# Five first token tiles get places of their own during the weight read, and the constants move to another DMA queue

## The diff under test

`xtile(i)` gives each of the first five tiles 4 KB per partition inside `T1`, seen as float32, and `xfd` gives each a semaphore of its own. Their loads wait for nothing and are issued ahead of w2 chunks 0, 2, 4, 6 and 8, where they stood ahead of chunks 1, 7, 13, 19 and 25. Tiles from 5 on use `xin` as they did, with `xild` counted from tile 5. The nine loads of constants are issued by ScalarE. The order of VectorE's, GpSimd's and TensorE's instructions stays.

```diff
+        xfirst = T1.ap().bitcast(F32)
+        def xtile(i):
+            if startup and i < 5:
+                return xfirst[:, D * i:D * (i + 1)]
+            return xin[:, :]
...
+        xfd = ph.sems("xfd", 5) if startup else []
+        base = 5 if startup else pre
...
+        def landed(i):
+            return xfd[i] if i < len(xfd) else xild
...
                 def load_x(i):
-                    if i > pre:
+                    if i > pre and not (startup and i < 5):
                         sync.wait_ge(q16d.h, q16d.at(i - pre))
                     r = rows_of(i)
-                    sync.dma_start(out=xin[:r, :], in_=xsrc[token0(i):token0(i) + r, :]
-                                   ).then_inc(xild.h, xild.up(16))
+                    sync.dma_start(out=xtile(i)[:r, :], in_=xsrc[token0(i):token0(i) + r, :]
+                                   ).then_inc(landed(i).h, landed(i).up(16))
...
                 if startup:
-                    for dst, s in [(self.ident, self.identd), (self.ident16, self.ident16d),
...
-                        sync.dma_start(out=dst[:], in_=s[:, :]).then_inc(cst.h, cst.up(16))
                     for c in range(NC):
-                        if c % 6 == 1 and c // 6 < 5:
-                            load_x(c // 6)
+                        if c % 2 == 0 and c // 2 < 5:
+                            load_x(c // 2)
                         sync.dma_start(out=big[:, 1024 * c:1024 * (c + 1)],
                                        in_=self.w2d[:, 1024 * c:1024 * (c + 1)]
                                        ).then_inc(ld[c].h, ld[c].up(16))
...
                     if s == 0:
-                        vector.wait_ge(xild.h, xild.at(16 * (i - pre + 1)))
+                        vector.wait_ge(landed(i).h,
+                                       landed(i).at(16 if i < base else 16 * (i - base + 1)))
...
                 if startup:
+                    for dst, src in [(self.ident, self.identd), (self.ident16, self.ident16d),
...
+                        scalar.dma_start(out=dst[:], in_=src[:, :]).then_inc(cst.h, cst.up(16))
                     for i in range(5):
                         for s in (2, 5, 7):
                             ln(i, s)
```

More of the change, by code:

```diff
@@ L342, in _ @@
                 if startup:
-                    for dst, s in [(self.ident, self.identd), (self.ident16, self.ident16d),
-                                   (self.identb, self.identbd), (self.onessb, self.onesd), (self.sel, self.seld),
-                                   (self.neg, self.negd), (self.cw, self.cwd),
-                                   (self.cb, self.cbd), (self.ccsb, self.ccd)]:
-                        sync.dma_start(out=dst[:], in_=s[:, :]).then_inc(cst.h, cst.up(16))
                     for c in range(NC):
-                        if c % 6 == 1 and c // 6 < 5:
-                            load_x(c // 6)
+                        if c % 2 == 0 and c // 2 < 5:
+                            load_x(c // 2)
                         sync.dma_start(out=big[:, 1024 * c:1024 * (c + 1)],
@@ L397, in ln @@
                             vector.bn_stats(sm["bn6"][:r, 6 * j:6 * j + 6],
-                                            xin[:r, 512 * j:512 * (j + 1)]
+                                            xtile(i)[:r, 512 * j:512 * (j + 1)]
                                             ).then_inc(vs.h, vs.up())
@@ L408, in ln @@
                         vector.wait_ge(xcd.h, xcd.at(i - pre + 1))
-                        vector.reduce_max(sm["amx"][:r, 0:1], xin[:r, :], axis=AX.X,
+                        vector.reduce_max(sm["amx"][:r, 0:1], xtile(i)[:r, :], axis=AX.X,
                                           apply_absolute_value=True).then_inc(vs.h, vs.up())
@@ L737, in ln @@
                         scalar.wait_ge(bnd.h, bnd.at(i - pre + 1))
-                        scalar.activation(xin[:r, :], xin[:r, :], AF.Identity,
+                        scalar.activation(xtile(i)[:r, :], xtile(i)[:r, :], AF.Identity,
                                           bias=sm["mv"][:r, 0:1], scale=-1.0
@@ L744, in ln @@
                             scalar.wait_ge(ltd.h, ltd.at(i - pre))
-                        scalar.activation(q16[:r, :], xin[:r, :], AF.Identity, bias=1536.0,
+                        scalar.activation(q16[:r, :], xtile(i)[:r, :], AF.Identity, bias=1536.0,
                                           scale=sm["fcol"][:r, 0:1]
@@ L792, in _ @@
                 if startup:
+                    for dst, src in [(self.ident, self.identd), (self.ident16, self.ident16d),
+                                     (self.identb, self.identbd), (self.onessb, self.onesd),
+                                     (self.sel, self.seld), (self.neg, self.negd),
+                                     (self.cw, self.cwd), (self.cb, self.cbd),
+                                     (self.ccsb, self.ccd)]:
+                        scalar.dma_start(out=dst[:], in_=src[:, :]).then_inc(cst.h, cst.up(16))
                     for i in range(5):
```

## What the kernel has to compute

```python
def act_quant(x):
    scale = 127.0 / clip(max(abs(x), axis=-1), 1e-05)
    return clip(round(x * scale), -128, 127) / scale
def weight_quant(w):
    scale = 1.0 / clip(mean(abs(w)), 1e-05)
    return clip(round(w * scale), -1, 1) / scale

def ffn(x, w1, conv_w, conv_b, w2):      # w1 4096x1024, w2 1024x4096
    h = bit_linear(x, w1)
    h = silu(depthwise_conv1d(h, conv_w, conv_b))   # width 3, over tokens
    return bit_linear(h, w2)

x = x + 0.5 * ffn(layernorm(x), ...)
x = x + attention(layernorm(x), ...)     # 16 heads of 64, relative bias
x = x + 0.5 * ffn(layernorm(x), ...)
```

## Baseline

| what | value |
|---|---|
| median of three runs | 3245.66 us |
| profiled execution: its own time / its span | 3244.23 us / 3242.7 us |
| spans of the eight cores | 3227.2 to 3242.7 us |
| TensorE busy | 2817.2 us (87%) |
| ScalarE busy | 2324.0 us (72%) |
| VectorE busy | 2220.9 us (68%) |
| GpSimd busy | 749.1 us (23%) |
| DMA, mean over the span | 81 GB/s |

### One profiled run, no edit

One profiled execution on the slowest core, in us unless ns is written; L12 is line 12 of the kernel. 1 busy time (PEld: TensorE's weight loads), 2 busy tenths in 40 slices (PEclk: granted clock), 3 DMA queues, 4 the chain that ended last, 5 costly groups with the idle time before them and its releaser, 6 DMA issues. The chain is left out here.

```text
span 3242.7 us, 55793 instructions; the slowest of 8 cores (3227.2 to 3242.7 us)
## 1 busy us (share of the span) xinstructions
PE 2817.2 (87%) x14456; PEld 1333.3 (41%) x14456; DVE 2220.9 (68%) x3415; ACT 2324.0 (72%) x3147; POOL 749.1 (23%) x895
## 2 busy tenths in 40 slices
PE   0256899999997999499989999999999997899998
PEld 0034343443443343244444444444444444444443
DVE  4678999999998794232215556666666556999893
ACT  1789767667666572433559999999999994777672
POOL 0011534434434220000011111111111111454220
PEclk9988999999999899799999999999999999999999
DMA  5610021111111101642334434333334332001101
GB/s 184 209 64 20 29 70 47 40 60 57 42 40 45 54 27 62 197 151 75 88 89 128 133 94 107 91 100 101 92 101 102 100 98 76 27 34 40 60 27 65
DMA packets 135516, 261.45 MB, mean 81 GB/s; under 512 B 29096, under 2 KB 63016, under 8 KB 135210
## 3 DMA queue, kind: packets, MB, share of 16 engines
q1 hardware_dynamic: 135210, 257.88, 26.9%
HBM read 202.65 MB, written 55.17 MB: 80 GB/s over the span
## 5 line engine op out<-in xcount | busy, mean ns | idle before, releaser
L1697 ACT ACTIVATE p3et<-p3sc 128x820 bf16<-128x820 f32 (+1 forms) x1056 | 817.2, 889 | 26.6 <-DVE p3sc L1544 17.1
L1603 PE MATMUL p3av<-p3et,p3vx 128*128 128x410 bf16 (+1 forms) x2560 | 655.3, 338 | 35.0 <-DVE p3avs L1433 34.5
L1589 PE MATMUL p3sc<-p3qd,p3kd 128*128 128x410 bf16 (+1 forms) x2560 | 652.0, 336 | 14.0 <-DMA p3qd<-qscr 8.6
L645 PE MATMUL f1psA<-T,f1big 128*128 128x512 fp8e4 x2048 | 489.3, 381 | 12.1 <-ACT f1big L848 8.4
L839 ACT ACTIVATE f1cv<-f1H,cbsb,cwsb 128x512 f32<-128x512 f32 x256 | 208.4, 814 | 240.5 <-DVE f1H L534 233.2
L899 POOL COPY f1small<-f1H 128x2 f32<-128x2 f32 x224 | 231.9, 1035 | 628.2 <-DVE f1H L534 427.8
L1544 DVE TENSOR_TENSOR p3sc<-p3sc,p3strip 128x410 f32<-128x410 f32 (+17 forms) x432 | 201.9, 467 | 248.6 <-PE p3sc L1589 236.3
L1603 PEld LDWEIGHTS p3av<-p3et,p3vx 128*128 128x128 bf16 x2560 | 240.6, 97 | 251.0 <-issue 68.4
L1729 POOL COPY p3vx<-V 128x2048 bf16<-128x2048 bf16 x80 | 151.7, 1896 | 791.3 <-PE p3av L1603 791.1
L1589 PEld LDWEIGHTS p3sc<-p3qd,p3kd 128*128 128x128 bf16 x2560 | 219.0, 97 | 274.6 <-issue 158.6
L645 PEld LDWEIGHTS f1psA<-T,f1big 128*128 128x128 f16 x2048 | 190.1, 97 | 266.6 <-issue 63.2
(11 more groups left out here) (194 smaller groups left out, 4164.9 us busy)
## 6 DMA issues: line engine op xcount, KB each, us to landing
p3kd<-kscr SPq DMA_DIRECT2D x160, 256.0 KB, 4.0
f1big<-w SPq DMA_DIRECT2D x64, 512.0 KB, 6.1
p3strip<-sscr SPq DMA_DIRECT2D x64, 359.0 KB, 5.0
f1big<-x SPq DMA_DIRECT2D x64, 256.0 KB, 4.4
x1s<-f1big SPq DMA_DIRECT2D x64, 256.0 KB, 2.9
p2in<-x1s SPq DMA_DIRECT2D x32, 512.0 KB, 4.8
f1xin<-x SPq DMA_DIRECT2D x31, 512.0 KB
kscr<-p2st SPq DMA_DIRECT2D x64, 128.0 KB, 2.3
```

What stands on the lines that cost most here:

```text
L645: ins = tensor.matmul(ps, yq[:, 512 * c + 128 * k:512 * c + 128 * (k + 1)], T2[:, 1024 * c + 512 * h:1024 * c + 512 * (h + 1)], start=Fals ...
L1589: ins = tensor.matmul(sc[n % 3][:, 512 * i:512 * i + qw], kd[s][:, c:c + 128], qd[s][i][:, 0:qw], start=True, stop=True)
L1603: ins = tensor.matmul(av[:, 0:qw], vx[b % 2][:, 128 * kt:128 * (kt + 1)], et[n % 4][:, QW * i:QW * i + qw], start=(t == 0 and i == 0), sto ...
L1697: scalar.activation(dst, src, AF.Exp).then_inc(expd.h, expd.up())
```

## Forecast, written ahead of the run

VectorE's w2 startup was taken to be bounded by transfers until chunk 8 (28.5 us), then VectorE's own 45 us, plus 2.2 to ScalarE's start: 75.7 instead of 108.9, 33 us less, so 3212 us from 3245.7, range 3203 to 3223.

## Measured

Change in run time: -1.0%.

The changed kernel takes 3213.72 us (median of four runs, 3209.21 to 3214.06) against 3245.41 us (median of four runs of the kernel before), 31.7 us less. The ratio of the runs is 0.9898, with a 95% interval of 0.9882 to 0.9914. The profiled execution took 3214.06 us with a span of 3212.5 us (core 5); the spans of the cores go from 3197.8 to 3212.5 us.

A forecast was written before the change was run, and what follows sets the result against it.

The forecast's parts named there:

- The queue makes the waits, own places remove them: Startup, SyncE's queue: tile loads wait for the previous tile's quantizing, holding chunks; VectorE idles 48.0 us; own places end this.
- five-fold: Startup: the repeated stall of VectorE for chunks behind waiting tile loads, such as 9.54 us until 55.85, removed by own places.
- The transfers get a rate limit, chunk 8 is summed at 28.5 us, and VectorE is busy for 45 us behind it: Startup: at 311 to 321 GB/s chunk 8 can be summed at 28.5 us; VectorE then works until 73.5 us.
- the sum: Startup: 28.5 us to chunk 8, some 45 us of VectorE, 2.2 us to ScalarE's start, making 75.7 us.
- 13 loads of 1.6 us: Startup transfers ahead of chunk 8's sum: about 21 us, plus 3 until data flows, 3 for constants, 1.5 slack.
- Four big tiles and nine chunks must land before the sum of chunk 8: Startup stream: tiles moved ahead of chunk 8 make about 13 x 1.6 = 21 us of transfers before its sum.
- The constants hold the first chunk back by 4 us: Start of SyncE's queue: constant loads delay the first w2 chunk by 4 us; moving them ends that.
- What follows should only slide: After 108.86 us: work paced by ScalarE and later TensorE only moves earlier, by the start's 33 us.
- The forecast gain of 33 us: ScalarE's ternary start moves from 108.9 to 75.7 us, and the time from 3245.7 to about 3212 us.
- The way to end slower, that eight streams at once get less than 174 GB/s each: Startup: memory shared by eight cores keeps VectorE waiting as long or longer, some 3252 us; chance of slower 0.01.

## Review

### Why the prediction was right, and which step of it was off

The main cause of the measured 31.7 us is that SyncE's queue no longer stops. In the kernel before, the load of a token tile waited until the tile before it was quantized, because both used one buffer, and the weight chunks behind it waited as well; VectorE idled 48.0 us for chunks in the first 110 us of the slowest core, 35.8 of them in four stalls. One of these, ahead of the sum at 55.85 us, took 9.54 us; the first wait and the other three stalls, in the kernel before, are these:

```profile
12.36 2.42 DVE L448 TENSOR_REDUCE f1small<-f1big 128x1 f32<-128x1024 f32 x2 [11.06 <-DMA f1big<-w]
...
35.41 2.48 DVE L448 TENSOR_REDUCE f1small<-f1big 128x1 f32<-128x1024 f32 x2 [9.66 <-DMA f1big<-w]
...
75.25 2.51 DVE L448 TENSOR_REDUCE f1small<-f1big 128x1 f32<-128x1024 f32 x2 [8.50 <-DMA f1big<-w]
...
94.27 2.52 DVE L448 TENSOR_REDUCE f1small<-f1big 128x1 f32<-128x1024 f32 x2 [8.09 <-DMA f1big<-w]
```

With a place for each tile VectorE idles 15.8 us for chunks, and ScalarE's first ternary step, which needs the sum over all chunks and is called the step start here, comes at 75.6 instead of 108.9 us on the slowest cores (74.8 instead of 104.6 in the mean of eight), and the mean span shrinks by 30.7 us. With the places alone, and the constants back on SyncE's queue, the step starts at 78.2 us, so the places make 26.4 of the 29.8 us. With chunks held again until a tile is quantized, and all else of the change kept, it starts at 99.7 us.

- **"The queue makes the waits, own places remove them": right, with a second half that was not named.** Freeing only the chunks, with the tiles still in one buffer but loaded from ScalarE's queue, took the step start to 91.9 us and not to 75: VectorE then waited 22.5 us for tiles. Holding only the chunks gave 99.7 us, and both waits 103.2. So the held chunks are the larger wait (24.9 us alone), the tile's round trip through one buffer the smaller (17.1 us), and they lay on top of each other (28.4 us together). The change removes both at once, which is why the forecast came out although it priced them as one. The prediction called the stall five-fold; it was four-fold, as the first tile waits for nothing.
- **"The transfers get a rate limit, chunk 8 is summed at 28.5 us, and VectorE is busy for 45 us behind it": right as a mechanism, with two terms mis-sized.** The sum of chunk 8 started at 30.3 us, 1.8 us late, and VectorE had 43.1 us left behind it (until 73.4), 1.9 us less than said. The two errors cancel, so that ScalarE started at 75.6 where 75.7 stood in the sum; agreement to 0.1 us is luck. The lateness lies ahead of the full stream: 13 loads of 1.6 us leave 9.5 us of the 30.3 where the sum had 7.5, and the core moved only 212, 266 and 297 GB/s in the three windows of 4 us from 4 to 16 us. The rate in the full stream was 315 to 339 GB/s, against the 311 to 321 read before. The Trainium skill, HBM Reference, Specifications, says that two cores share a domain and that each gets about 358 GB/s when both stream; the trace is at 0.88 to 0.95 of it.
- **"Four big tiles and nine chunks must land before the sum of chunk 8": right, but little hangs on it.** With the tiles back at their old positions (places kept) chunk 8 was summed 5 us earlier, at 25.4 us on one core, as three tiles fewer stand ahead of it. The step started only 1.4 us earlier (73.4 against 74.8), with no difference in the mean span (3204.5 against 3204.2); 3 to 5 us had been expected before that run. A stream that carries a tile with every six chunks needs 7 x 1.6 = 11.2 us for six chunks, and VectorE needs 6 x 1.8 = 10.8 us; both are estimates, from 512 KB at some 320 GB/s and from 43.1 us for the last 24 chunks. Spread out, the tiles make the stream about as slow as VectorE, and small waits go on until 60.5 us instead of ending at 30.3. That last wait is ahead of chunk 26, which has all four tiles ahead of it in either order.
- **"The constants hold the first chunk back by 4 us": right at the first chunk, but it reaches the end of the stage only together with the places.** With own places the constants were worth 4.4 us of VectorE's first wait (11.8 against 7.4 on one core) and 3.4 us of the step start (78.2 to 74.8). Moved alone they were worth 1.4 us of the step start and no measurable time (ratio 0.998, 0.995 to 1.001), as the later stalls swallowed the head start: on one core the four stalls grew from 35.8 to 39.7 us.
- **"What follows should only slide": right in the mean, not on each core.** From the step start to the end of the span the eight cores take 3130.3 us in the mean before and 3129.4 after, but single cores take 6.1 us less to 9.9 us more than before. The forecast gain of 33 us used the slowest core before (108.9 to 75.7). Between the slowest cores the start did move by 33.3 us (to 75.6), and their spans by 30.2 (3242.7 to 3212.5): 3.1 us of the gain were lost behind the startup, and why stays open. Measured over all cores the start moved 29.8 us, and the time 31.7.
- **The way to end slower, that eight streams at once get less than 174 GB/s each, did not come.** From 20 to 60 us each of the eight cores moved 328 to 333 GB/s in the mean.

### What to carry to other kernels

When a queue issues in order, look behind a load that has to wait: count what it holds back, and count the load's own trip as well, since freeing one of the two leaves the other in its place (here 17 or 25 of 28 us). Bound the gain by the stream that comes after the stall: bytes over the rate of a full window, beside the busy time of the engine that consumes them; where both are nearly equal (11.2 and 10.8 us for six chunks here), reordering loads moves waits about and hardly shortens them (by 1.4 us here). A small head start ahead of a chain of stalls is worth little until the stalls are gone.

### What the runs showed of the hardware that was not expected

A load on a second queue does not get a quick turn. Beside a stream of chunks on SyncE's queue, a 512 KB tile from ScalarE's queue was used by VectorE, which stood waiting for it, 9.4 us after its issue, and 3.9 us after it when nothing else ran. If both queues had shared the engines equally, half of the stream's 320 GB/s would have cost 3.3 us instead of 1.6 for the data, about 5.6 us in all, an estimate from these numbers. The Trainium skill, DMA: Bandwidth & Descriptors, Queues, rings and completion order, says that an engine takes turns between the queues that have work, one packet at a time. The trace agrees that the two interleave, as the core went on moving 307 to 329 GB/s in the windows from 40 to 52 us, with the tile among it; but by the estimate the tile got less than an equal share of the bytes. Why stays open.

Where the queue stops and starts again, neighbouring cores fall apart. With own places but the chunks held, one core of each of the pairs 0/1, 2/3, 4/5 and 6/7 started the ternary step 8.7 to 8.9 us later than the other (94.6 and 103.4 us on cores 0 and 1). The kernel before shows the same (108.6 and 99.3 us), and the changed kernel, with a steady stream, does not: its eight cores lie within 3.1 us. At the step start the even stream brought the slowest core some 4 us more than the mean (110.2 to 76.3 us, against 104.6 to 74.8). That did not reach the time: the longest span shrank by 30.2 us and the mean by 30.7, as the cores differed more behind the step start. The Trainium skill, HBM Reference, Specifications, says that the two cores of a domain share its bandwidth and that a core alone measures about 425 GB/s. In the kernel before a window of 4 us on core 3 did reach 416 GB/s, and the same window on core 2, its neighbour, shows 1 GB/s:

```profile
56.00:60.00 4.00, 0.00 (x0) 0.00 (x0) 3.86 (x5) 0.00 (x0) 0.00 (x0) 1.00 1.02 416
56.00:60.00 4.00, 0.00 (x0) 0.00 (x0) 3.79 (x6) 0.21 (x1) 0.12 (x1) 1.00 0.00 1
```

From 32 to 36 us, with both loading, core 3 moved 290 and core 2 334 GB/s. Each core's times count from the start of its own span, so such windows lie only roughly side by side. That contention inside a pair makes one core late is my reading of it; no run here kept one core of a pair quiet throughout.
